# A first subtraction moved ahead of comparisons, and folds of weights moved from VectorE to identity matmuls

**Trace summary.** One profiled execution on the slowest core, in us unless ns is written; L12 is line 12 of the kernel. 1 busy time (PEld: TensorE's weight loads), 2 busy tenths in 40 slices (PEclk: granted clock), 3 DMA queues, 4 the chain that ended last, 5 costly groups with the idle time before them and its releaser, 6 DMA issues.

```text
span 255.3 us, 5969 instructions
## 1 busy us (share of the span) xinstructions
PE 231.0 (90%) x2246; PEld 218.6 (86%) x2246; DVE 176.3 (69%) x410; ACT 158.0 (62%) x280; POOL 161.5 (63%) x167
## 2 busy tenths in 40 slices
PE   0859914996999999999999999999999999999995
PEld 0437604995999999999999999999999999999994
DVE  4692999999994199819981998299829972990101
ACT  5467888677866486648664866486638663866301
POOL 2778777788777777777777777777777774000000
PEclk9979985899999999999999999999999999999999
DMA  6971110134303421342134213421342032102110
GB/s 250 364 281 13 17 11 12 15 77 131 60 12 81 111 46 15 76 112 45 13 80 110 43 14 78 110 44 13 77 110 44 13 79 47 28 4 66 41 26 1
DMA packets 16463, 17.68 MB, mean 69 GB/s; under 512 B 4344, under 2 KB 13800, under 8 KB 16320
## 3 DMA queue, kind: packets, MB, share of 16 engines
q1 hardware_dynamic: 10674, 13.44, 19.1%
q0 software_dynamic: 5120, 2.63, 7.6%
q10 hardware_dynamic: 654, 1.42, 1.5%
HBM read 11.50 MB, written 0.70 MB: 48 GB/s over the span
## 4 chain that ended last, share of the span: by engine, by line
PE 61%; DVE 3%; issue 1%; DVEq 0%
PE ring L910 28%; PE z_ps L924 14%; PE h_ps L984 5%; PE h_ps L957 5%; PE h_ps L950 3%; PE z_ps L931 2%; DVE pairs L579 1%; PE z_ps L939 1%; PE ring L957 1%; PE z_ps L950 1%; PE h_ps L961 1%; PE z_ps L941 1%; DVE bd L574 1%; DVE xe L554 0%; DVE own L558 0%
## 5 line engine op out<-in xcount | busy, mean ns | idle before, releaser
L460 POOL DMA_INDIRECT emb<-in_tbl,ids_now x160 | 160.7, 1005 | 52.2 <-issue 48.2
L910 PE MATMUL ring<-bd,pairs 128*91 128x108 f32 (+1 forms) x1024 | 100.2, 260 | 8.7 <-DVE bd L574 8.5
L910 PEld LDWEIGHTS ring<-bd,pairs 128*91 128x91 f32 (+1 forms) x1024 | 98.0, 169 | 10.0 <-issue 9.6
L741 ACT ACTIVATE prod<-ring 91x432 f32<-91x432 f32 (+1 forms) x128 | 67.4, 529 | 24.8 <-PE ring L910 24.5
L741 ACT ACTIVATE bd<-xe 32x416 f32<-32x416 f32 x48 | 46.7, 973 | 25.7 <-DVE xe L554 25.3
L579 DVE TENSOR_TENSOR pairs<-own,xe 128x896 f32<-128x896 f32 (+1 forms) x64 | 54.7, 913 | 0.6 <-PE ring L910 0.2
L924 PEld LDWEIGHTS z_ps<-prod,vt 128*128 128x128 f32 x416 | 47.6, 192 | 1.4 <-ACT vt L741 1.1
L924 PE MATMUL z_ps<-prod,vt 128*128 128x128 f32 x416 | 47.8, 276 | 0.9 <-ACT vt L741 0.9
L501 DVE TENSOR_SCALAR chosen<-ids_across,row_of 125x768 bf16<-125x768 int32 x64 | 39.5, 685 | 2.6 <-DMA ids_across<-in_picked_ids 2.1
L511 DVE TENSOR_REDUCE emb<-h_ps 128x160 f32<-128x480 f32 x8 | 5.2, 656 | 43.3 <-PE z_ps L950 34.6
L1068 PE MATMUL ring<-w1s,w2t 128*128 128x365 f32 x52 | 21.0, 562 | 10.2 <-DVE w1s L533 7.5
(11 more groups left out here) (64 smaller groups left out, 155.9 us busy)
## 6 DMA issues: line engine op xcount, KB each, us to landing
ids_across<-in_picked_ids SPq DMA_DIRECT2D x8, 384.0 KB
emb<-in_tbl,ids_now POOLq DMA_INDIRECT x160
extra_sb<-prod SPq DMA_DIRECT2D x24, 78.0 KB
prod<-prod SPq DMA_DIRECT2D x8, 175.5 KB
w2t<-in_L_rec_W SPq DMA_DIRECT2D x1, 1216.0 KB, 10.7
prod<-prod SPq DMA_DIRECT2D x8, 143.0 KB
wt_sb<-in_W_top SPq DMA_DIRECT2D x2, 512.0 KB, 12.9
prod<-in_small_tables ACTq DMA_DIRECT2D x1, 768.0 KB, 6.4
```

The lines of the kernel that those rows point to most:

```text
L460: pool.indirect_dma_start(out=emb[par][:, K * f:K * f + K], out_offset=None, in_=tables[f][:, :], in_offset=bass.IndirectOffsetOnAxis(ap=i ...
L741: return nc.scalar.activation(dst, src, ACT.Copy)
L910: mm = pe.matmul(tile_bank(t, m)[0:ROWS[x], u * NJ * NG:(u + 1) * NJ * NG], pairs[:, s, ROW0[x]:ROW0[x] + ROWS[x]], bd[par][:, s].rearrang ...
```

**Old kernel.**

- median of 3 runs: 257.16 us (257.13 to 258.13)
- profiled execution, its span: 257.37 us, 255.3 us
- busy: PE, PEld: 231.0 us (90%), 218.6 us
- busy: DVE, ACT, POOL: 176.3, 158.0, 161.5 us
- chain that ended last: PE 61%, DVE 3%
- folds on VectorE (line 634): 100 instructions, 16.9 us

**Reference program.**

```python
e = jnp.stack([tbl_0[ids[:, 0]], ..., tbl_25[ids[:, 25]]], axis=1)   # (1024, 26, 32)
x1 = jnp.einsum('bik,bjk,hij->bhk', e, e, W1) + b1[None, :, None]    # h = 128
x2 = jnp.einsum('bik,bjk,hij->bhk', x1, e, W2) + b2[None, :, None]
z = jnp.sum(jnp.concatenate([x1, x2], axis=1), axis=-1)              # (1024, 256)
h = jnp.concatenate([z, dense_ctx], axis=1)
h = jnp.maximum(h @ W_top1 + b_top1, 0.0)
h = jnp.maximum(h @ W_top2 + b_top2, 0.0)
y = h @ W_top3
```

**Modification.** VectorE's first subtraction of the table split comes ahead of all comparisons, the second comes between their halves, and ScalarE's third rounding comes before copy 7 of V where it came before copy 9. The folds of pairs of W with a field of A leave VectorE. After the 26 fills and the three turned runs of the first-order weights, TensorE sums them in four ring banks: in each, a matmul with the identity brings in the present value, and further matmuls with the identity add the terms. ScalarE copies the four banks back to `v` after its last copy of V and ahead of the block diagonal. The extra weights are emptied before the packing of A, where that came after it.

```diff
-ROUNDED_BEFORE = (1, 9)
+ROUNDED_BEFORE = (1, 7)
...
+FOLDS = [(x, f, n, r, m) for x in (1,) for f, n, r, m in (
+    (0, NA, 0, HALF2), (0, NA, HALF2, CROSSED - HALF2), (0, N1, CROSSED, N1 * N2), (N1, N2, CROSSED, N1 * N2))]
...
+        def folded_part(i):
+            x, f, n, r, m = FOLDS[i]
+            to = (NA * VS + f * VS + r) if x == 0 else (f * VS + WW + r)
+            return view(v, to, [(VS, n), (1, m)]), view(ring_of(FOLD0 + i), 0, [(m, n), (1, m)])
...
+            subtract_part(0)
             choose(0, 0, CHUNKS // 2)
-            subtract_part(0)
+            subtract_part(1)
             choose(0, CHUNKS // 2)
-            subtract_part(1)
...
             def fold_v():
-                fold_ww_with_a(False)
+                fold_aa_with_w(False)
                 dve.wait_ge(v_folding, 5)
-                fold_ww_with_a(True)
-                fold_aa_with_w(False)
-                dve.wait_ge(v_folding, 7)
                 fold_aa_with_w(True)
...
-                    n = ADDED_FILL0 + len(VT_OF_W)
+                    n = ADDED_FILL0 + len(VT_OF_W) + len(VT_OF_EXTRA)
                     pack_w()
                     empty_vt(ADDED_FILL0, n)
                     pack_a()
...
+            for i in range(len(FOLDS)):
+                act.wait_ge(fills, FOLD0 + i + 1)
+                copy(*folded_part(i)).then_inc(emptied_s, 1)
             act.wait_ge(mlp_in, MLP_LOADS * 16)
...
+            def fold(i):
+                x, f, n, r0, rows = FOLDS[i]
+                dst, bank = folded_part(i)
+                early_slot(FOLD0 + i)
+                pe.matmul(bank, ident[:], dst, start=True, stop=False)
+                terms = []
+                for r, p, q, dims in pair_runs():
+                    if not r0 <= r < r0 + rows:
+                        continue
+                    terms += [(r, p, q, dims)]
+                    if p != q:
+                        terms += [(r, q, p, [(m, dr, dq, dp) for m, dr, dp, dq in dims])]
+                for k, (r, p, q, dims) in enumerate(terms):
...
+                        src = view(v, (NA + p) * VS + AW + q * NA + f,
+                                   [(1, n)] + [(dp * VS + dq * NA, m) for m, dr, dp, dq in dims])
+                    mm = pe.matmul(view(ring_of(FOLD0 + i), r - r0, [(rows, n)] + [(dr, m) for m, dr, dp, dq in dims]),
+                                   ident[:], src, start=False, stop=k == len(terms) - 1)
+                mm.then_inc(fills, 1)
...
+            pe.wait_ge(emptied_s, FOLD0)
+            for i in range(len(FOLDS)):
+                fold(i)
             tile(0, 0, first=True)
```

More of the change, by code:

```diff
@@ L185 @@
 V_FILL = [V_FILL0 + EARLY.index(j) for j in range(NF)]
-PRE = V_FILL0 + len(EARLY)
+FOLD0 = V_FILL0 + len(EARLY)
+FOLDS = [(x, f, n, r, m) for x in (1,) for f, n, r, m in (
+    (0, NA, 0, HALF2), (0, NA, HALF2, CROSSED - HALF2), (0, N1, CROSSED, N1 * N2), (N1, N2, CROSSED, N1 * N2))]
+PRE = FOLD0 + len(FOLDS)
 ADDED_FILL0 = PRE + NFILL
@@ L191, in vt_run @@
 def vt_run(n):
-    if V_FILL0 <= n < PRE:
+    if FOLD0 <= n < PRE:
+        return None
+    if V_FILL0 <= n < FOLD0:
         return EARLY[n - V_FILL0] if isinstance(EARLY[n - V_FILL0], tuple) else None
@@ L659, in fold_aa_with_w @@
                 last.then_inc(v_folding, 1)
[L661 to L670, removed]
             def fold_a():
@@ L774, in pack_w @@
             def pack_w():
-                act.wait_ge(v_folding, 6)
+                act.wait_ge(v_folding, 4)
                 pack(WW + ROWS[1], [(VS, NA), (1, CROSSED - IN_A)], IN_A, [(VS, NA), (1, CROSSED - IN_A)])
@@ L788, in pack_a @@
             def pack_a():
-                act.wait_ge(v_folding, 8)
+                act.wait_ge(v_folding, 6)
                 pack(NA * VS + AW, [(VS, NW), (1, IN_A)], 0, [(VS, NW), (1, IN_A)])
@@ L1024, in turn_v @@
                     mm.then_inc(fills, 1)
+            def fold(i):
[11 more added lines that the diff above has]
+                for k, (r, p, q, dims) in enumerate(terms):
+                    if x == 0:
+                        src = view(v, p * VS + AW + q + f * NA, [(NA, n)] + [(dp * VS + dq, m) for m, dr, dp, dq in dims])
+                    else:
+                        src = view(v, (NA + p) * VS + AW + q * NA + f,
[3 more added lines that the diff above has]
+                mm.then_inc(fills, 1)
             def tile(t, par, first=False, last=False):
@@ L1038, in tile @@
                     for i, runs in enumerate((VT_OF_W, VT_OF_EXTRA, VT_OF_A)):
-                        pe.wait_ge(v_folding, 8 if i == 2 else 6)
                         pe.wait_ge(v_packed, i + 1)
+                        if i == 2:
+                            pe.wait_ge(v_folding, 6)
                         turn_v(n, n + len(runs))
@@ L1057, in _ @@
             pe.wait_ge(w1_spare, 1)
-            for n in range(V_FILL0, PRE):
+            for n in range(V_FILL0, FOLD0):
                 if vt_run(n):
```

**Effect.** Change in run time: +2.1%.

The changed kernel takes 262.58 us (median of 4 runs, 262.25 to 262.97) against 257.14 us for the kernel before on the same chip: a ratio of 1.0211, 95% interval 1.0176 to 1.0246, so it is slower, by 5.4 us. The runs of the kernel before on the chip of the first four experiments spread from 255.75 to 259.99 us, so positions in the traces are compared beside the ratios.

What follows compares the result with a forecast made beforehand. The start of tile 0's interactions was taken to set the time: products 1.9 us later, less 0.2 us gained at the other end, make +1.7 us, so 258.8 us was predicted, range 257.0 to 260.3.

Steps and rivals of the forecast that it cites:

- Where the time moves: From about 64 us TensorE works nearly without a gap, so the time follows the start of tile 0's interactions.
- The gain of the earlier subtraction: In the fills of V, the last copy of V moves from 33.6 us to about 29.8 us.
- the wait that ends: Before the fills of V, ScalarE waits 4.26 us for the subtraction and TensorE loses 2.69 us; this is removed.
- the slow restart: On TensorE after that wait, eight fills take 6.75 us against 6.3 for ten later; some 1.7 us comes back.
- a new wait at the third rounding: During the fills of V, about 0.6 us of new waiting at the third rounding reduces the gain.
- The length of the folds: On TensorE after V, 3,380 columns at the fills' rate take 5.8 us; with 24 short matmuls, 7.2 us, ending at 37.1.
- What follows the folds: On ScalarE, bank copy 0.5, then 0.2, block diagonal 3.8 and 1.9 us: products at 43.5 us, 1.9 us later.
- The gain at the other end: Before the interactions, VectorE's folds held ScalarE 0.79 us, but emptying extra weights, 0.64 us, moves ahead: 0.2 us gained.
- The rival, a clock that stays up: At tile 0's products, shorter idle keeps TensorE's clock up, saving about 2.5 of 14.38 us: 256.4 us; no separate chance given.

Runs made afterwards that it cites:

- the first four experiments: Kernel before with earlier subtraction alone, 255.32 us; changed kernel with block diagonal ahead of fold copies, 255.70; terms read in order, 260.34; half the identity, 260.59.

**Why the prediction was right on the direction and wrong on the size.**

**Main cause.** The kernel became 5.4 us slower because the folds stand between V and tile 0's products twice: 11.69 us of identity matmuls on TensorE, and behind the last of them ScalarE's 5.79 us for the block diagonal, during which TensorE waits. ScalarE takes its work in program order and was busy for 1.30 us of those 11.69. With nothing changed but ScalarE's order (block diagonal first, fold copies after it) the products start at 41.47 us and not at 47.77, and the kernel takes 255.70 us, 0.7% less than the kernel before (ratio 0.9929). With the earlier subtraction alone, and no folds on TensorE, they start at 38.57 us: beside the block diagonal the same 11.69 us of folds cost the products 2.9 us, ahead of it 9.2 us.

**Where the time moves: right.** The prediction held that the time follows the start of tile 0's interactions, since TensorE works nearly without a gap from there. That start moved by 5.26 us (64.23 to 69.49) and the span by 5.2 us. It held for a start 1.5 us earlier too (block diagonal first: the span shrank by 1.6 us), but not for more: with the earlier subtraction alone the interactions start 3.3 us earlier and the span shrinks by 2.1 us, because VectorE then waits 1.94 us for tile 1's gathered rows, and TensorE 1.18 us for VectorE.

**The gain of the earlier subtraction: right.** The last copy of V was to move from 33.6 to about 29.8 us, and the folds, which wait for it, start at 29.79 us. The sum was the wait that ends and the slow restart that goes with it, less a new wait at the third rounding.

**The length of the folds: this step failed.** The prediction took 3,380 columns at the rate of the fills, 5.8 us, and allowed 1.4 us, without a working, because 24 of the matmuls are short: 7.2 us. They took 11.69 us, 4.5 us more, and most of that went into the time (262.58 us where 258.8 was predicted). The count of columns was correct; the short terms cost 3.6 us over their columns where 1.4 was allowed, and the slow reading of the long terms, 2.0 us, was left out:

- The short terms (13 to 91 columns) are 48 instructions of 0.11 to 0.12 us on average, 5.5 us in all, where the fills' rate gives 1.9 us. Read from neighbouring elements they stayed at 0.108 us. With 64 columns of the identity in place of 128, those of 13 to 39 columns fell to 0.05 to 0.06 us, and those of 65 and 78 columns stayed at 0.11 and 0.14 us, the rate of the slow reading below. So up to some 65 columns the load of 128 columns of weights sets their time, however few columns follow it. The Trainium skill (TensorE: Matmul & The Clock Gate, section LDWEIGHTS) gives columns / 1.2 in ns for a load, an estimate of 107 ns for 128 columns; the 0.108 us agrees. The kernel before had no row that gives this figure by itself: its 13 transposes against the identity came 0.108 us apart (1.41 us of loads), but 128 columns at the rate of its fills take 0.110 us as well.
- The long terms (294 and 252 columns) run at half the rate: 0.505 us for 294 columns where the same number read from neighbouring elements took 0.245 us. Their innermost elements lie 52 or 1,608 bytes apart in `v`, 13 or 402 fp32 values. The eight instructions cost 2.0 us too much. The Trainium skill (Advanced Engine Details and Errata, section SBUF Cachelines) says that reads that touch another 16-byte line each time are penalised; these do, and the run bears it out.

The two costs add up to 3.6 + 2.0 = 5.6 us over the 5.8 us of columns, 11.4 of the 11.69 us.

**What follows the folds: right.** A copy of 0.5 us, a small operation, and 5.7 us of block diagonal were predicted; 41.48 to 47.77 us is 6.29 us. With the folds at their true length the same sum gives 29.8 + 11.7 + 0.5 + 0.2 + 5.7 = 47.9 us.

**The gain at the other end: right, and small.** Predicted were 0.2 us, since VectorE's folds held up ScalarE's packing by 0.79 us only and the emptying of the extra weights moved ahead of it. The stretch from the products to the interactions shrank by 0.37 us. With these folds left out altogether, on both engines, it shrank by 0.28 us against the kernel with the earlier subtraction alone, and the span by 0.9 us; of the rest, 0.7 us lies in the products, which ran at the lower clock for a shorter time, and whether the folds have a part in that is open. So taking 5.6 of the last 11.2 us of folds from VectorE ended a wait of a few tenths of a us, and it could be worth 0.9 us of the span (1.8 us of the median) at most.

**The rival, a clock that stays up: wrong here.** TensorE idled 6.29 us and came back at a granted 0.50 for at least 3.2 us; the products gained 0.48 of the 2.5 us that this would have given. With the block diagonal filled first there is no gap ahead of the products: the granted clock stayed at 1.00 and the first 32 instructions took 3.14 us. So the mechanism exists, but the change as made leaves the gap.

**What to carry to other kernels.**

Before work is moved to another engine, ask what stands behind it in the program order of every engine that touches it: here a 0.4 us copy on ScalarE carried 5.79 us of unrelated, urgent work behind it. Sums by identity matmul are not priced by columns alone: here each matmul loaded the identity anew and cost at least that load (0.11 us an instruction, two instructions for fp32), and twice the column time when the moving elements lay apart. Taking a long block of work off an engine that isn't the binding one (VectorE's folds) is worth about the wait that it ends, which the profile showed as 0.79 us.

**What the runs showed of the hardware that was not expected.**

- Reading 294 fp32 columns of a matmul from elements 52 bytes or more apart took 0.505 us an instruction, and from neighbouring elements 0.245 us, at a granted clock of 1.00. Both spacings, 52 and 1,608 bytes, cost the same.
- An instruction of 13 to 91 fp32 columns took 0.108 us on average with 128 columns of weights and neighbouring elements; with 64 columns of weights and spaced elements it took 0.05 to 0.06 us at 13 to 39 columns, and 0.11 and 0.14 us at 65 and 78 columns.
- Two matmuls of 64 columns of weights each, into the two halves of a bank's rows, ran side by side: those of 364 fp32 columns started at 29.86 and 29.87 us. The four instructions of that present value were through in 0.67 us (the next starts at 30.53 us); two instructions with 128 columns of weights took 0.72 us (29.79 to 30.51 us).
- Products that followed the folds without a gap ran at the full rate at once (0.098 us an instruction); after 6.29 us of idle time the granted clock was 0.50 for at least 3.2 us.
